# Second norm's statistics in two groups of eight tiles, with moved root, moved first rows and moved output-weight loads, in a fused transformer block

## The chip, the cores and the metric

The kernel runs on one core of one Trainium2 chip. The metric is the device time of one execution in microseconds (us), lower is better. The profile and the trace come from one execution that the hardware profiler recorded. Engines: PE (TensorE) multiplies matrices, DVE (VectorE) and ACT (ScalarE) do elementwise work, POOL is GpSimd, SP issues most of the DMAs.

## The reference

The input `x` is 64 x 32 x 256; three residual blocks follow each other. Cut to what matters here:

```python
x = x + xattn(ctx, ctx, layernorm(x), ...)       # one head over 257 context rows for each batch entry
x = x + linear_attn(layernorm(x), w_qkv, w_gate, w_out)   # 16 heads, elu+1, cumulative sums, gate
x = x + moe(layernorm(x), gate_w, w1, w2, w3)    # 8 experts, top 2
# layernorm(x) = (x - mean(x)) / sqrt(var(x) + 1e-5)
```

The second of the three layernorms, the one in front of the linear attention, is the one whose statistics the change regroups.

## The kernel before

The 2048 rows of `x` are 16 tiles of 128 rows (`NT = 16`, tiles 0 to 15), held in SBUF as `x_all` for the whole kernel. Each engine has its own hand-written instruction order, and semaphores join them. Four stages follow each other: cross attention (tiles one by one), linear attention (rounds of two tiles, `NR = 8`), routing, and the experts (39 tiles of gathered rows).

**Cross attention** is a software pipeline. `xstep(t)` on PE does, in this order: `scores(t)` (L511) of tile t against its context `ctx_t`, the transpose `tr(t + 2)` (L489), `pv(t - 1)` (L530 and L533) against `ctx_n`, the product `qk(t + 1)` (L499), the transposes of the probabilities `p_tr(t)` (L521, L522), `c_tr(t - 1)` (L543) and `proj(t - 2)` (L552). Below, "step t" is PE's `xstep(t)`, from the start of `scores(t)` to the start of the next step. For the same tile DVE takes the maximum `mx`, its negative `nmx` (L1133, L1135), after the exponential the reciprocal `rrs` and `p_last` (L1141, L1142), then `cn` of the tile before (L1151), the residual sum into `x_all` of the tile two back (L1158), the first norm's rows `xn` three ahead (L1104) and `bn_stats` of the new residual (L1075). ACT copies `xnT` (L836), takes the exponential `prob` (L852), then `qkT` (L844), `pT` (L860) and `cT` (L868). `p_tr(t)` needs `p_last` of tile t, which needs the exponential of tile t.

SP issues the loads in a fixed order. In front stand the weights, the constants, the four quarters of `x` and the loads of tiles 0 and 1; then `w_out` (1024 KB) and `gw` (8 KB) (L357, L358), which nothing reads before the linear attention and the routing; then, for each tile t from 2 on, `load(t, p)`: a piece of the linear attention's weights into `stage` (L347, waits until GpSimd has split piece t - 2), `ctx_t` (L327, waits for `scores(t - 2)`), `ctx_n` (L352, waits for `pv(t - 3)`) and the small `ctx_l` (L353). After tile 15 the first expert's weights follow (L364). GpSimd, tile by tile, adds a bias to `x_all` (L409), casts the stage's piece to `wa_hi` (L412) and subtracts to get `wa_lo` (L414).

**The second norm** needs, from `bn_stats` of each tile, a mean and a reciprocal root. `variance` (eight small DVE instructions, L1086 to L1096), `deviation` (the root on ACT, L818, which needs another activation table than the exponential and so brings a table load before it and one after it) and `inverse` (a DVE reciprocal, L1100) do this for a group of tiles at once. The first group is tiles 0 to 11 (`LN2_T = 12`): all three stand behind step 13's work and ahead of `mx` and the exponential of tile 14. The second group is tiles 12 to 15, in the first linear-attention round.

`a_lns(0)` on DVE writes the normalised rows `xn2` of tiles 0 and 1 (L1104); PE transposes them (`a_trs(0)`, L577), ACT and DVE make `xT_hi` and `xT_lo` (L893, L1199), and PE begins the linear attention (`a_qks`, L453 to L455) in between the last cross-attention steps. PE's order there is `xstep(14)`, `a_trs(0)`, `xstep(15)`, wait for all pieces split and for `w_out` and `gw`, `a_qks`. On DVE `a_lns(0)` stands behind all of `xstep(14)`, whose last parts wait for `proj(12)`. From there on the linear attention's rounds are the engines' own hand-written orders, chained by semaphores, and no instruction of them is touched except the width of the second group's small ones.

Of the kernel before, what the change touches and what calls it, by code (L numbers as in the profile page):

```python
# [16 lines left out]
P = 128  # L17
# [3 lines left out]
BT = P // T  # L21
NT = B // BT
# [81 lines left out]
def build(nc, ctx, a, out):  # L104
# [173 lines left out]
    FIRST_LN = (slice(0, NT // XQ), slice(NT // XQ, NT))  # L278
    LN2_T = NT - BT
    SECOND_LN = (slice(0, LN2_T), slice(LN2_T, NT))  # L280
# [37 lines left out]
    def _(sp):  # L318
# [36 lines left out]
        for t in range(2):  # L355
            load(t, t)
        sp.dma_start(w_out[:, :, :], a["w_out"].rearrange("(c p) n -> p c n", p=P)).then_inc(l_wo, 16)  # L357
        sp.dma_start(gw[:, :, :], a["gate"].rearrange("(c p) n -> p c n", p=P)).then_inc(l_wo, 16)  # L358
        for t in range(2, NT):
            load(t, t % 2)  # L360


        def load_expert(e):
# [86 lines left out]
    def _(pe):  # L450
# [278 lines left out]
        pe.wait_ge(s_split_lo, NPIECE)  # L729
        pe.wait_ge(l_wo, 32)  # L730
        wait(pe, a_lo, 1)
# [82 lines left out]
    def _(act):  # L814

        def deviation(n, ts, k):
            act.wait_ge(s_var, k + 1)
            act.activation(rstd[n][:, ts], rstd[n][:, ts], ACT.Sqrt, bias=eps[:, 0:1]).then_inc(s_sqrt, 1)  # L818
# [51 lines left out]
        def xstep(t, p):  # L870
            xT_ev(t + 2, p)
            if isinstance(t, int) and t == 0:
                deviation(0, FIRST_LN[1], 1)
            exp(t, p)
            qk_ev(t + 1, 1 - p)
            pT_ev(t, p)
            cT_ev(t - 1, 1 - p)

        for t in range(-2, LN2_T + 2):
            xstep(t, t % 2)  # L880
        deviation(1, SECOND_LN[0], len(FIRST_LN))
        for t in range(LN2_T + 2, NT - 1):
            xstep(t, t % 2)
# [185 lines left out]
    def _(dve):  # L1069
# [116 lines left out]
        NR = NT // 2

        def a_lns(r):
            if not valid(r, NR):
                return  # L1190
            wait(dve, a_tr, r)
            for s in range(2):
                normed(xn2[:, s, :], 2 * r + s, 1, a_ln)

# [391 lines left out]
```

## Time and profile before

| | us |
|---|---|
| median of 3 runs | 871.98 |
| lowest and highest | 870.95, 873.74 |
| the profiled execution | 874.67 |
| its span in the trace | 872.8 |

The span runs from the first to the last recorded instruction; 1.87 us of the profiled execution lie around it. A row of a timeline gives an instruction's start, its duration, its engine, line, operation and tiles, and in brackets how long the engine had been idle and what released it. The profile's PEclk is the granted TensorE clock, 1.0 for the full 2.4 GHz and 0.5 for 1.2 GHz.

### The profile page before, as it was taken

How to read it: one execution, taken by the hardware profiler on the slowest of the kernel's cores; microseconds unless marked ns; L12 is line 12 of the kernel's file. 1: busy time of each engine (PE TensorE's matmuls, PEld its weight loads, DVE VectorE, ACT ScalarE, POOL GpSimd, SP SyncE). 2: the span in 40 equal slices, each digit the busy share in tenths (PEclk: the TensorE clock that was granted, in tenths of full speed). 3: DMA queues.
4: the chain of work that ended last, by engine and by line, in shares of the span. 5: the costliest groups of instructions: out<-in, count | busy, mean ns of one | idle time of the engine just before them, and what ended most of it. 6: DMA issues, size and time to landing. Idle time of an engine off the chain costs nothing.

```text
span 872.8 us, 23910 instructions
## 1 busy us (share of the span) xinstructions
PE 800.7 (92%) x9166; PEld 693.0 (79%) x9166; DVE 642.8 (74%) x1044; ACT 556.3 (64%) x858; POOL 252.9 (29%) x149
## 2 busy tenths in 40 slices
PE   5899989999999999999753799999999999999994
PEld 4466578899989999897643688898888889889883
DVE  4344443757747576464766699999999999999991
ACT  2344547645646556373211689999999999999981
POOL 2344400000000000000000155555554655555551
PEclk8799999999999999998665799999999999999997
DMA  9999910000000000007262244554554455455442
GB/s 344 404 409 415 419 72 2 2 15 3 26 28 3 27 3 26 18 12 304 122 228 111 81 134 121 148 146 127 139 153 129 129 151 141 120 153 143 125 136 45
DMA packets 31769, 115.90 MB, mean 133 GB/s; under 512 B 4465, under 2 KB 11570, under 8 KB 26578
## 3 DMA queue, kind: packets, MB, share of 16 engines
q1 hardware_dynamic: 22834, 100.17, 31.9%
q0 software_dynamic: 8864, 14.69, 7.9%
q8 instruction: 56, 0.92, 0.4%
q14 instruction: 15, 0.12, 0.0%
HBM read 105.27 MB, written 9.57 MB: 132 GB/s over the span
## 4 chain that ended last, share of the span: by engine, by line
PE 83%; DVE 6%; DMA 4%; issue 2%; ACT 2%; SPq 1%; POOLq 0%; POOL 0%; DVEq 0%; ACTq 0%
PE ps L453 21%; PE ps L455 20%; PE ps L454 20%; PE ps L795 4%; PE ps L641 3%; PE ps L620 2%; PE ps L552 2%; PE ps L629 2%; PE ps L499 2%; PE ps L533 1%; DMA stage<-in_w_a 1%; PE ps L511 1%; DMA ctx_t<-in_ctxT 1%; PE ps L758 1%; PE ps L691 1%
## 5 line engine op out<-in xcount | busy, mean ns | idle before, releaser
L1433 DVE TENSOR_TENSOR w_lo<-w,w_hi 128x1024 fp32r<-128x1024 f32 x156 | 186.2, 1213 | 1.4 <-issue 1.4
L1000 ACT ACTIVATE w_hi<-w 128x1024 fp32r x156 | 161.0, 1057 | 10.1 <-DMA w<-in_w 9.0
L439 POOL DMA_INDIRECT out_x<-y_sb,slot_row x39 | 130.3, 3341 | 112.7 <-ACT y_sb L1032 112.7
L453 PE MATMUL ps<-w_hi,xh 128*128 128x512 f32 x312 | 127.0, 407 | 1.3 <-DVE xl L1519 1.3
L455 PE MATMUL ps<-w_hi,xl 128*128 128x512 f32 x312 | 123.0, 394 | 0.0
L454 PE MATMUL ps<-w_lo,xh 128*128 128x512 f32 x312 | 122.8, 393 | 0.0
L453 PE MATMUL ps<-xT_hi,wa_hi 128*128 128x256 f32 x384 | 111.7, 291 | 0.6 <-DVE kT L1215 0.6
L454 PE MATMUL ps<-xT_lo,wa_hi 128*128 128x256 f32 x384 | 107.5, 280 | 0.8 <-issue 0.8
L455 PE MATMUL ps<-xT_hi,wa_lo 128*128 128x256 f32 x384 | 107.4, 280 | 0.0
L428 POOL DMA_INDIRECT xs_sb<-xn_d,slot_row x39 | 68.0, 1743 | 105.5 <-PE ps L758 77.7
L1011 ACT ACTIVATE w_hi<-w_sb 128x1024 fp32r<-128x1024 f32 x78 | 82.7, 1061 | 24.6 <-PE ps L455 11.8
L453 PE MATMUL ps<-w_hi,hh 128*128 128x256 f32 x312 | 92.1, 295 | 2.9 <-DVE hl L1526 2.9
L1505 DVE TENSOR_TENSOR w_lo<-w_sb,w_hi 128x1024 fp32r<-128x1024 f32 x78 | 91.7, 1214 | 2.2 <-ACT w_hi L1011 2.2
L454 PE MATMUL ps<-w_lo,hh 128*128 128x256 f32 x312 | 89.0, 285 | 0.0
L455 PE MATMUL ps<-w_hi,hl 128*128 128x256 f32 x312 | 89.0, 285 | 0.0
L453 PEld LDWEIGHTS ps<-xT_hi,wa_hi 128*128 128x128 f32 x384 | 72.2, 188 | 2.9 <-issue 1.7
L454 PEld LDWEIGHTS ps<-xT_lo,wa_hi 128*128 128x128 f32 x384 | 72.1, 188 | 2.7 <-issue 2.7
L455 PEld LDWEIGHTS ps<-xT_hi,wa_lo 128*128 128x128 f32 x384 | 73.1, 190 | 0.0
L453 PEld LDWEIGHTS ps<-w_hi,xh 128*128 128x128 f32 x312 | 59.2, 190 | 13.4 <-DVE xl L1519 1.9
L455 PEld LDWEIGHTS ps<-w_hi,xl 128*128 128x128 f32 x312 | 59.3, 190 | 13.1
L899 ACT ACTIVATE neg<-ps 128x512 f32<-128x512 f32 x64 | 37.9, 593 | 49.7 <-PE ps L455 48.8
L454 PEld LDWEIGHTS ps<-w_lo,xh 128*128 128x128 f32 x312 | 59.4, 190 | 11.4
(200 smaller groups left out, 1716.3 us busy)
## 6 DMA issues: line engine op xcount, KB each, us to landing
w_sb<-in_w SPq DMA_DIRECT2D x78, 512.0 KB, 4.3
ctx_t<-in_ctxT SPq DMA_DIRECT2D x16, 1028.0 KB, 9.5
ctx_n<-in_ctxN SPq DMA_DIRECT2D x16, 1024.0 KB
w<-in_w SPq DMA_DIRECT2D x8, 2048.0 KB, 14.2
stage<-in_w_a SPq DMA_DIRECT2D x16, 256.0 KB, 9.1
x_all<-in_x SPq DMA_DIRECT2D x4, 512.0 KB, 9.6
out_x<-x_all POOLq DMA_DIRECT2D x8, 256.0 KB, 3.4
xn_d<-xn POOLq DMA_DIRECT2D x8, 256.0 KB, 3.0
```

What stands on the lines that cost most here:

```text
L428: pool.indirect_dma_start(xs_sb[:, :], None, xn_d, bass.IndirectOffsetOnAxis(slot_row[:, t:t + 1], 0)).then_inc(f_xs, 16)
L439: pool.indirect_dma_start(out, bass.IndirectOffsetOnAxis(slot_row[:, t:t + 1], 0), y_sb[:, :], None, compute_op=ALU.add).then_inc(f_st, 16)
L453: pe.matmul(dst, l_hi, r_hi, start=first, stop=False)
L454: pe.matmul(dst, l_hi, r_lo, start=False, stop=False)
L455: return pe.matmul(dst, l_lo, r_hi, start=False, stop=last)
L641: m = pe.matmul(ps[h * HD:(h + 1) * HD, 4 + b, (s * FC + c) * T:(s * FC + c + 1) * T], v_sb[rows, s, (2 * c + h) * HD:(2 * c + h + 1) * HD ...
L795: m = pe.transpose(ps[:, 4 + c // 4, (c % 4) * P:(c % 4 + 1) * P], h_sb[:, c * P:(c + 1) * P], ident)
L899: act.activation(neg[:, n % 2, :], ps[:, n % 4, :], ACT.Relu, scale=-1.0).then_inc(a_neg, 1)
L1000: act.activation(w_hi[:, c, :].rearrange("p (c n) -> p c n", c=DC), w13[:, bass.ds(e, 1), c % 2, :, c // 2 * 512:(c // 2 + 1) * 512].rearr ...
L1011: act.activation(w_hi[:, 4 + c, :], src, ACT.Copy).then_inc(f_dhi, 1)
L1433: dve.tensor_tensor(w_lo[:, c, :].rearrange("p (c n) -> p c n", c=DC), w13[:, bass.ds(e, 1), c % 2, :, c // 2 * 512:(c // 2 + 1) * 512].re ...
L1505: dve.tensor_tensor(w_lo[:, 4 + c, :], src, w_hi[:, 4 + c, :].bitcast(F32), ALU.subtract).then_inc(f_dlo, 1)
```

## The change

The group border moves from 12 to 8 tiles, so that both groups have 8. `variance` of the first group now stands on DVE behind step 9's work. The root stands on ACT inside `xstep(11)`, right behind the exponential of tile 11 (the twelfth) and ahead of `qk_ev(12)`. The reciprocal and `a_lns(0)` stand on DVE behind step 13's work and ahead of `mx` of tile 14; before, `a_lns(0)` stood behind step 14's work. On SP, the loads of `w_out` and `gw` move behind the loads of tile 15. PE's wait for these two loads goes; ACT's own wait for them, ahead of its first use of `w_out`, stays.

```diff
-    LN2_T = NT - BT
+    LN2_T = NT // 2
@@ SP
         for t in range(2):
             load(t, t)
+        for t in range(2, NT):
+            load(t, t % 2)
         sp.dma_start(w_out[:, :, :], a["w_out"].rearrange("(c p) n -> p c n", p=P)).then_inc(l_wo, 16)
         sp.dma_start(gw[:, :, :], a["gate"].rearrange("(c p) n -> p c n", p=P)).then_inc(l_wo, 16)
-        for t in range(2, NT):
-            load(t, t % 2)
@@ PE
         pe.wait_ge(s_split_lo, NPIECE)
-        pe.wait_ge(l_wo, 32)
@@ ACT
             exp(t, p)
+            if t == LN2_T + 3:
+                deviation(1, SECOND_LN[0], len(FIRST_LN))
             qk_ev(t + 1, 1 - p)
...
-        for t in range(-2, LN2_T + 2):
-            xstep(t, t % 2)
-        deviation(1, SECOND_LN[0], len(FIRST_LN))
-        for t in range(LN2_T + 2, NT - 1):
+        for t in range(-2, NT - 1):
             xstep(t, t % 2)
@@ DVE
         variance(1, SECOND_LN[0], x_bn)
-        inverse(1, SECOND_LN[0], len(FIRST_LN))
         for t in range(LN2_T + 2, NT - 1):
+            if t == NT - 2:
+                inverse(1, SECOND_LN[0], len(FIRST_LN))
+                dve.wait_ge(l_z, 32)
+                a_lns(0)
             xstep(t, t % 2)
...
-        dve.wait_ge(l_z, 32)
-        a_lns(0)
         a_lo_ev(0)
         xstep(NT - 1, 1)
```

SP's order behind the loads of tile 1, before (the names are the transfers' targets and sources):

```order
L352 DMA ctx_n_77<-in_ctxN 128x2048
L353 DMA ctx_l<-in_ctxL 4x256
L357 DMA w_out<-in_w_out 128x8x256
L358 DMA gw<-in_gate 128x2x8
L347 DMA stage<-in_w_a 128x512 [waits s_split_lo]
L327 DMA ctx_t<-in_ctxT 128x2056 [waits x_sc]
```

and SP's order behind the loads of tile 15, now:

```order
L352 DMA ctx_n_77<-in_ctxN 128x2048 [waits x_pv]
L353 DMA ctx_l<-in_ctxL 4x256
L361 DMA w_out<-in_w_out 128x8x256
L362 DMA gw<-in_gate 128x2x8
L365 DMA w_69<-in_w 128x4096
```

The two loads have moved past fourteen tiles' loads; tile 2's `stage` now follows tile 1's `ctx_l` directly.

ACT before, from `cT` at the end of its step 13 through the exponential of tile 14:

```order
L868 ACTIVATE cT<-ps 128x256 [waits x_out,x_ct]
L818 ACT_TABLE_LOAD
L818 ACTIVATE rstd_57<-rstd_57,eps 128x12 [waits s_var]
L852 ACT_TABLE_LOAD [waits x_pt]
L852 ACTIVATE prob,rs<-ps,nmx 128x257 [waits x_nmax]
L844 ACTIVATE qkT<-ps,c_qk 128x128 [waits x_sc,x_qk]
```

ACT now, from the exponential of tile 11 through that of tile 12:

```order
L852 ACTIVATE prob,rs<-ps,nmx 128x257 [waits x_pt,x_nmax]
L818 ACT_TABLE_LOAD
L818 ACTIVATE rstd_57<-rstd_57,eps 128x8 [waits s_var]
L844 ACTIVATE qkT<-ps,c_qk 128x128 [waits x_sc,x_qk]
L844 ACTIVATE qkT<-ps,c_qk 128x128
L860 ACTIVATE pT<-ps 128x256 [waits x_pv,x_pt]
L861 ACTIVATE pTl<-ps 4x128
L868 ACTIVATE cT<-ps 128x256 [waits x_out,x_ct]
L836 ACTIVATE xnT<-ps 128x256 [waits x_qk,x_tr]
L852 ACT_TABLE_LOAD [waits x_pt]
L852 ACTIVATE prob,rs<-ps,nmx 128x257 [waits x_nmax]
```

The first table load and the root now stand behind an exponential, and the second load stands ahead of the next one, with the copies of a step in between.

DVE before, from the end of step 13's work to `xT_lo` (`mean_54` and `rstd_57` are the second norm's, `xn_120` is `xn2`):

```order
L1075 BN_STATS bn_1_51<-x_all 128x6 [waits x_x1]
L1086 TENSOR_TENSOR mean_54<-bn_1_51 128x12 [waits x_bn]
...
L1096 TENSOR_TENSOR rstd_57<-rstd_57,sq 128x12 [waits s_part]
L1100 RECIPROCAL rstd_57<-rstd_57 128x12 [waits s_sqrt]
L1133 TENSOR_REDUCE mx<-ps 128x1 [waits x_sc,s_rstd]
...
L1158 TENSOR_TENSOR x_all<-ps,x_all 128x256 [waits x_bias,x_out]
L1075 BN_STATS bn_1_51<-x_all 128x6 [waits x_x1]
L1104 TENSOR_SCALAR xn_120<-x_all,mean_54,rstd_57 128x256 [waits l_z]
L1104 TENSOR_SCALAR xn_120<-x_all,mean_54,rstd_57 128x256
L1199 TENSOR_TENSOR xT_lo<-ps,xT_hi 128x512 [waits a_hi]
```

and DVE now, the same place:

```order
L1074 BN_STATS bn_1_51<-x_all 128x6 [waits x_x1]
L1099 RECIPROCAL rstd_57<-rstd_57 128x8 [waits s_sqrt]
L1103 TENSOR_SCALAR xn_120<-x_all,mean_54,rstd_57 128x256 [waits l_z,s_rstd]
L1103 TENSOR_SCALAR xn_120<-x_all,mean_54,rstd_57 128x256
L1141 TENSOR_REDUCE mx<-ps 128x1 [waits x_sc]
...
L1166 TENSOR_TENSOR x_all<-ps,x_all 128x256 [waits x_bias,x_out]
L1074 BN_STATS bn_1_51<-x_all 128x6 [waits x_x1]
L1202 TENSOR_TENSOR xT_lo<-ps,xT_hi 128x512 [waits a_hi]
```

The eight variance instructions have left this place (they stand ahead of `mx` of tile 10), and the reciprocal and the two `xn2` rows stand ahead of `mx` of tile 14.

## Rows read from the trace of the kernel before

**Rows 1.** The page: busy time of each engine.

```profile
PE 800.7 (92%) x9166; PEld 693.0 (79%) x9166; DVE 642.8 (74%) x1044; ACT 556.3 (64%) x858; POOL 252.9 (29%) x149
```

**Rows 2.** Stretches: engine busy times, granted clock, DMA share, GB/s.

```profile
24.00:28.00 4.00, 2.84 (x20) 1.64 (x22) 1.28 (x6) 2.75 (x7) 0.69 (x1) 0.50 1.10 362
92.00:96.00 4.00, 4.00 (x45) 2.45 (x38) 2.07 (x8) 1.24 (x5) 1.31 (x2) 1.00 1.02 421
```

**Rows 3.** Timeline of SP's queue in the opening: start, duration, line, target and source.

```profile
11.18 0.70 SPq L357 DMA_DIRECT2D w_out<-in_w_out  x1
11.93 11.36 SPq L358 DMA_DIRECT2D gw<-in_gate  x1
23.33 0.81 SPq L347 DMA_DIRECT2D stage<-in_w_a  x1
24.18 0.43 SPq L327 DMA_DIRECT2D ctx_t<-in_ctxT  x1
```

**Rows 4.** Timeline of PE in the opening: steps 0 to 3.

```profile
20.66 1.94 PE L511 MATMUL ps<-ctx_t,qkT 128*32 128x257 f32 x16 [0.81 <-ACT qkT L844]
...
34.70 1.07 PE L511 MATMUL ps<-ctx_t,qkT 128*32 128x257 f32 x16 [1.82 <-DMA ctx_t<-in_ctxT]
...
36.79 1.94 PE L533 MATMUL ps<-ctx_n,pT 128*32 128x256 f32 x16
...
41.77 1.08 PE L511 MATMUL ps<-ctx_t,qkT 128*32 128x257 f32 x16
```

**Rows 5.** The load of `ctx_t` for tile 14: issue on SP, and landing.

```profile
92.67 0.33 SPq L327 DMA_DIRECT2D ctx_t<-in_ctxT  x1
...
DMA to landing us min/median/max: 9.8/9.8/9.8
```

**Rows 6.** Timeline of all engines, step 13, an undisturbed one.

```profile
97.06 1.08 PE L511 MATMUL ps<-ctx_t,qkT 128*32 128x257 f32 x16
...
98.93 0.48 ACT L852 ACTIVATE prob<-ps,nmx 128x257 f32<-128x257 f32 x1
...
99.61 0.21 DVE L1142 TENSOR_SCALAR p_last<-con,prob 128x4 f32<-128x4 f32 x1
...
101.09 0.38 PE L521 MATMUL ps<-con,prob 128*128 128x128 f32 x2
...
101.29 0.62 ACT L844 ACTIVATE qkT<-ps,c_qk 128x128 f32<-128x128 f32 x2 [1.80 <-PE ps L499]
```

**Rows 7.** Timeline of all engines, step 14 and the first transposes behind it.

```profile
102.59 1.08 PE L511 MATMUL ps<-ctx_t,qkT 128*32 128x257 f32 x16
...
103.62 0.18 DVE L1086 TENSOR_TENSOR mean<-bn 128x12 f32<-128x12 f32 x1
...
104.58 0.17 DVE L1096 TENSOR_TENSOR rstd<-rstd,sq 128x12 f32<-128x12 f32 x1
104.79 0.30 ACT L818 ACTIVATE rstd<-rstd,eps 128x12 f32<-128x12 f32 x1 [0.34 <-DVE rstd L1096]
105.11 1.28 ACT L852 ACT_TABLE_LOAD   x1
105.12 0.23 DVE L1100 RECIPROCAL rstd<-rstd 128x12 f32<-128x12 f32 x1 [0.37 <-ACT rstd L818]
...
106.41 0.48 ACT L852 ACTIVATE prob<-ps,nmx 128x257 f32<-128x257 f32 x1
106.60 1.26 POOL L414 TENSOR_TENSOR wa_lo<-stage,wa_hi 128x512 f32 x1 [0.16 <-POOL wa_hi L412]
...
107.08 0.81 DVE L1142 TENSOR_SCALAR p_last<-con,prob 128x4 f32<-128x4 f32 x1
...
107.95 0.44 PE L521 MATMUL ps<-con,prob 128*128 128x128 f32 x2 [1.56 <-DVE p_last L1142]
...
110.48 0.72 DVE L1104 TENSOR_SCALAR xn<-x_all,mean,rstd 128x256 f32<-128x256 f32 x2
...
111.25 0.66 PE L577 MATMUL ps<-con,xn 128*128 128x128 f32 x4 [1.61 <-DVE xn L1104]
```

More of the change, by code:

```diff
@@ L1120, in _, with a_lns @@
             dve.tensor_scalar(bvb[:, ec, :], ones, bvc[:, ec:ec + 1], None, ALU.mult).then_inc(s_bvb, 1)
+        NR = NT // 2
+        def a_lns(r):
+            if not valid(r, NR):
+                return
+            wait(dve, a_tr, r)
+            for s in range(2):
+                normed(xn2[:, s, :], 2 * r + s, 1, a_ln)
         def ln(t, p):
@@ L1181, in _ @@
         variance(1, SECOND_LN[0], x_bn)
-        inverse(1, SECOND_LN[0], len(FIRST_LN))
         for t in range(LN2_T + 2, NT - 1):
+            if t == NT - 2:
+                inverse(1, SECOND_LN[0], len(FIRST_LN))
+                dve.wait_ge(l_z, 32)
+                a_lns(0)
             xstep(t, t % 2)
[L1186 to L1193, printed above, removed]
         def a_lo_ev(r):
```

## The prediction

> **What bounds the kernel now.** I read the page first: PE is busy for 92% of the span [rows 1], so an edit pays only where PE stands still or runs at the low clock. Then the stretches: in the cross attention the 16 DMA engines are full as well, at 421 GB/s [rows 2]. The timelines of SP and PE in the opening show who is late there, the landing of `ctx_t` shows how much room the transfers have at the end of the stage, and the timeline around step 14 shows where the second norm stops PE. T(t) is the start of step t on PE. An undisturbed step lasts 102.59 - 97.06 = 5.53 us [rows 6, 7].
>
> Two places lose time. In the opening SP's issue of `gw` is held for 11.36 us, from 11.93 to 23.29, and only then come `stage` and, at 24.18, `ctx_t` of tile 2 [rows 3]; PE waits 1.82 us for the latter and starts step 2 at 34.70 [rows 4]. Around step 14 PE waits 1.56 us for `p_last`, which waits for root, table load and exponential, and then 1.61 us for `xn2` [rows 7].
>
> Two things limit what an earlier opening can give. The transfers form one full stream: `ctx_t` of tile 14 lands at 92.67 + 9.8 = 102.47 [rows 5], and T(14) is 102.59. So in this kernel PE and the stream arrive at the end of the stage together, and from here on T(14) is the later of the two.
>
> **Part 1, the loads of `w_out` and `gw` go last.**
> The stream: 1024 KB less in front are 1.05 MB / 421 GB/s = 2.5 us, so `ctx_t` of tile 14 lands at about 99.98. The 8 KB of `gw` go in small packets; the stretch in which they are on the way moved 362 GB/s at a full share against 421 [rows 2], at most (421 - 362) x 4 us / 421 = 0.56 us. I count them at nothing and keep 0.56 us for the range.
> PE: `ctx_t` of tile 2 waits only for `scores(0)`, over at 22.60 [rows 4], so it can be issued 1.5 us sooner and has 2.5 us less ahead of it. It lands about 2.5 to 4 us sooner, and PE was ready 1.82 us before. T(2) becomes 32.88. Step 2 then lasted 41.77 - 34.70 = 7.07 us, since PE's clock had fallen behind that wait: eight `pv` products took 1.94 us [rows 4]. If the wait is gone I expect no fall: 7.07 - 5.53 = 1.54 us more. PE alone would reach step 14 at 32.88 + 12 x 5.53 = 99.2, and at 100.8 if the clock falls all the same.
> SP: the two issues now stand ahead of the expert's load at 101 us. If `gw` is held for 11.36 us again, this delays a load whose next successor waits for the linear attention's values anyway: nothing. `w_out` lands some 12 us behind its new issue near 98 and ACT first reads it behind the first attention round, tens of microseconds later. PE's wait for it falls away without a gain, since it had long been met.
>
> **Part 2, the variance of eight tiles ahead of `mx` of tile 10.** Eight instructions from 103.62 to 104.75, 1.13 us [rows 7], right behind `bn_stats`, where `mx` normally stands. So everything up to `p_last` slips by about 1.15 to 1.2 us. `p_last` is normally over at T + 2.76 and PE wants it at T + 4.03 [rows 6]: room for 1.27. Cost 0 to 0.1 us. The second group is 8 wide in place of 4; these instructions last as long at 12, nothing.
>
> **Part 3, the root and two table loads in steps 11 and 12.** Table load and root are 1.28 + 0.30 us [rows 7]. Behind an exponential ACT stands idle for 1.80 us, until `qk` is done [rows 6]: hidden, no cost. The second table load stands ahead of the exponential of tile 12, where ACT is free only at about T + 1.9, when that exponential would start. It pushes it by 1.28 us, against the same room of 1.27. `p_last` and `cn` come behind each other on DVE and `c_tr` wants `cn` soon: 0.1 to 0.3 us.
> The table load of step 14 ends at 105.11 + 1.28 = 106.39 and the exponential starts at 106.41 [rows 7]: a switch costs ACT 1.28 us here. The Trainium skill ("ScalarE: Activation LUTs", What ACT_TABLE_LOAD costs) states about 1.28 us for the load and 1.38 us of drain, 2.66 us for each switch. By that rule, which speaks against this change, the sum would be some 2.5 us smaller; the trace disagrees with it, by the 0.02 us just read.
>
> **Part 4, step 14 and the first rows.** From T(14) to `a_trs(0)` it took 111.25 - 102.59 = 8.66 us [rows 7]. Without both waits it is 8.66 - 1.56 - 1.61 = 5.5 us, and with PE's start latency behind them about 5.3: a gain of 3.2 to 3.4. What is late next: DVE now puts the reciprocal (0.23 us) and two rows (0.72) ahead of `mx` [rows 7]. They start at about 103.62 - 102.59 = T + 1.03, so `mx` starts at T + 2.0 and not right behind the scores at T + 1.2. `p_last` slips by 0.8 from T + 2.76 to T + 3.6, and PE wants it at about T + 3.7, as step 14 has one transpose less. With `cn` behind it this costs 0.1 to 0.3 us. One more thing can hit it: the `p_last` of 0.81 us instead of 0.21 ended where GpSimd's `wa_lo` (106.60 to 107.86) ended [rows 6, 7]. GpSimd's pieces move with the stream; `wa_lo` should start at 106.60 - 2.5 = 104.1, which is T + 4.1, half a microsecond behind `p_last`. I take 3.1 us for this part; the bounds are 3.4 and, with one full hit, 3.4 - 0.3 - 1.3 = 1.8.
> `ctx_t` of tile 15 comes 5.7 us behind that of tile 14, near 105.7, and `scores(15)` wants it near 100.0 + 5.3 + 0.6 = 105.9: just in time.
>
> **The sum.** PE alone reaches step 14 at 99.2 plus 0.2 to 0.4 for parts 2 and 3, about 99.6; the stream allows about 100.0. The stream decides, T(14) = 100.0, gain 2.6 us; parts 2 and 3 lie inside its slack. With part 4's 3.1 that is 5.7 us. Everything behind hangs on semaphores and on PE, and I see no clocked event that it could run into. The profiled execution goes from 874.67 to about 869.0 us (span 867.1); it lies 2.7 us above the median of 871.98, which goes to **866.3 us**. Bounds: 3.1 + 3.4 = 6.5 us (`gw`'s time counted), and 1.0 + 1.8 = 2.8 us where GpSimd hits `p_last` in steps 10, 12 and 14 or the clock falls in step 2. That is 865.5 to 869.2.
>
> **The rivals.**
> *GpSimd's subtraction meets `p_last`.* If `wa_lo` stands at T + 3 to T + 4 in steps 10, 12 and 14, where `p_last` now comes late, each meeting costs up to the rest of its 1.26 us. Two in front make PE's path 99.6 + 2 x 1.1 = 101.8, a gain of 0.8 us at T(14), and one in step 14 leaves 1.9: 2.7 us in all, **869.3 us**; one or two hits give 867 to 868.5. For it: it happened in step 14 [rows 7]. Against it: with the shift that I expect `wa_lo` starts behind T + 4. Chance 0.16. The Trainium skill ("SBUF — State Buffer", Who interferes with whom) states this as a lock between the two engines, which the second to come waits out whole; the trace's one case agrees.
> *The opening gives nothing.* The issue that is held is the next one in the queue, whichever it is, so tile 2's transfers start as late as now. PE then keeps its old T(14), plus 0.3, and part 4 alone gives 2.8 us: **869.2 us**. Against it: less is queued in front of it. Chance 0.08.
> *A table switch holds ACT for twice its load.* At 2 x 1.28 us the first switch with its root overruns the gap by 2.56 + 0.30 - 1.80 = 1.1 us, the second pushes tile 12 by 1.3 us more. Less 0.4 us of slack 2.0 us are lost at T(14), and 3.7 us stay: **868.3 us**. Against it: 0.02 us between load and exponential. Chance 0.03. It is what the rule of the Trainium skill named in part 3 would do.
> *The time is given back.* A later stage waits for something that does not move with PE, such as the experts' weights: **872 us**. Against it: their issues wait for the attention's own semaphores. Chance 0.09.
> *Slower: the clock.* The new, smaller waits in steps 10 to 14 come in a row, and PE enters the attention's first round at 1.2 GHz, as it did in the opening (0.50 in the stretch from 24 to 28 [rows 2]). Each microsecond there costs half a microsecond. The gain of 5.7 is gone after 11.4 us at the low level; at 18 us of it, the end is 9.0 - 5.7 = 3.3 us later, **875.3 us**. Against it: the two larger waits of now left the clock at 1.0. Chance 0.04.
>
> **How the numbers follow.** Forecast 0.60. A measurement can tell about 0.3% from no change, which is 2.6 us, a time of 869.4. Faster by more: the forecast, nearly all of the first rival and half of the second and third, 0.79. Within: the fourth and the rest, 0.17. Slower: 0.04. The range for 8 in 10 reaches from the low bound less the spread of the runs, 864.6, to just beyond the two rivals at 869.2 and 869.3, 869.9.
>
> **What would show it.** SP: no issue of 11 us in front, `ctx_t` of tile 2 near 22.7. PE: step 2 at 32.9 and 5.5 us long at clock 1.0; step 14 near 100.0, with a wait for `ctx_t` there or in steps 12 and 13; `a_trs(0)` 5.3 to 5.7 us later and without a wait for `xn2`. ACT: `qkT` in step 11 not late, the exponential of tile 12 near T + 3.2. I am wrong if `p_last` shows 0.8 us or more in several steps, if step 2 still waits, or if the distance from `a_trs(0)` to the end changes by over 1 us.

## The result, and the profile after

The kernel now takes 870.85 us, the median of 22 runs (865.08 to 877.78). The kernel before, run in turn with it, takes 874.31 us (22 runs), so the ratio is 0.9952, with a 95% interval of 0.9929 to 0.9976: 4.2 us faster, between 2.1 and 6.2. The forecast was 5.7 us faster and 866.3 us. The sign is right and the time is not: 870.85 lies above the upper end of the range, 869.9. Of the miss of 4.55 us, 2.3 lie in the level (the 871.98 from which I counted was the median of three runs, low against 874.31) and 2.2 in the gain, 3.5 between the two medians (4.2 by the ratio) in place of 5.7. Medians here and below are over all runs, while a ratio leaves out runs that lie over 1.5% above the fastest of their kernel.

The profiled execution took 870.45 us, span 868.6. The opening is as forecast on SP. Behind the loads of tile 1 stand `stage` and `ctx_t` of tile 2 (start, duration, line, transfer), in place of [rows 3]:

```profile
11.53 0.40 SPq L353 DMA_DIRECT2D ctx_l<-in_ctxL  x1
20.37 0.33 SPq L347 DMA_DIRECT2D stage<-in_w_a  x1
22.83 0.33 SPq L327 DMA_DIRECT2D ctx_t<-in_ctxT  x1
...
98.90 3.88 SPq L362 DMA_DIRECT2D gw<-in_gate  x1
```

Nothing is held for 11 us; the issue of `gw`, now at 98.90, is held for 3.88 and delays only an expert's load. On PE, against [rows 4]:

```profile
26.66 0.45 PE L522 MATMUL ps<-con,prob 128*128 128x128 f32 x2 [1.55 <-DVE p_last L1150]
...
27.15 1.08 PE L512 MATMUL ps<-ctx_t,qkT 128*32 128x257 f32 x16
...
32.07 1.07 PE L512 MATMUL ps<-ctx_t,qkT 128*32 128x257 f32 x16 [0.22 <-issue]
...
37.57 0.64 PE L512 MATMUL ps<-ctx_t,qkT 128*32 128x257 f32 x8
```

T(2) is 32.07 and step 2 lasts 5.50 us, without a wait for `ctx_t`. The stretches (columns as in [rows 2]) show why step 1 is short too, 4.92 us: the granted clock is 0.81 and then 1.00 where it had been 0.50 and then 0.78.

```profile
24.00:28.00 4.00, 2.44 (x25) 1.50 (x23) 1.48 (x7) 3.20 (x8) 1.00 (x3) 0.81 1.03 418
28.00:32.00 4.00, 3.85 (x39) 2.35 (x33) 1.67 (x6) 1.53 (x6) 1.59 (x2) 1.00 1.03 411
```

The new work in step 11, between the exponential and `qkT`, costs nothing, and in step 12 the second table load pushes the exponential as forecast:

```profile
84.77 1.28 ACT L818 ACT_TABLE_LOAD   x1
...
86.06 0.30 ACT L818 ACTIVATE rstd<-rstd,eps 128x8 f32<-128x8 f32 x1
...
86.55 0.62 ACT L844 ACTIVATE qkT<-ps,c_qk 128x128 f32<-128x128 f32 x2 [0.18 <-PE ps L500]
...
89.77 1.28 ACT L852 ACT_TABLE_LOAD   x1
91.06 0.48 ACT L852 ACTIVATE prob<-ps,nmx 128x257 f32<-128x257 f32 x1
91.11 1.27 POOL L415 TENSOR_TENSOR wa_lo<-stage,wa_hi 128x512 f32 x1 [0.16 <-POOL wa_hi L413]
...
91.74 0.66 DVE L1150 TENSOR_SCALAR p_last<-con,prob 128x4 f32<-128x4 f32 x1
...
92.46 0.33 PE L522 MATMUL ps<-con,prob 128*128 128x128 f32 x1 [0.41 <-DVE p_last L1150]
```

The last three rows are something I had given 0.16: `p_last` meets GpSimd's `wa_lo`, 0.66 us in place of 0.21, and PE waits 0.41. It happens in step 10 too (`p_last` 0.70, PE 0.24). The meeting alone costs nothing: in steps 3 to 8 of this trace `p_last` is met as well and lasts 0.61 to 1.23 us, but it starts at T + 2.5, PE does not wait and the steps stay at 5.52 to 5.54 us. Step 8 starts at 65.21:

```profile
67.75 1.23 DVE L1150 TENSOR_SCALAR p_last<-con,prob 128x4 f32<-128x4 f32 x1
```

It costs where the moved work has made `p_last` late, at T + 3.1 to T + 3.9. So it is in step 14, against [rows 7]:

```profile
99.60 1.08 PE L512 MATMUL ps<-ctx_t,qkT 128*32 128x257 f32 x16
...
100.52 0.18 DVE L1099 RECIPROCAL rstd<-rstd 128x8 f32<-128x8 f32 x1
...
100.74 0.74 DVE L1103 TENSOR_SCALAR xn<-x_all,mean,rstd 128x256 f32<-128x256 f32 x2
...
102.67 1.26 POOL L415 TENSOR_TENSOR wa_lo<-stage,wa_hi 128x512 f32 x1 [0.16 <-POOL wa_hi L413]
102.71 1.25 DVE L1150 TENSOR_SCALAR p_last<-con,prob 128x4 f32<-128x4 f32 x1
...
104.01 0.44 PE L522 MATMUL ps<-con,prob 128*128 128x128 f32 x2 [0.62 <-DVE p_last L1150]
...
105.54 0.60 PE L578 MATMUL ps<-con,xn 128*128 128x128 f32 x4
```

`a_trs(0)` starts at 105.54, 5.71 us earlier than in [rows 7], and does not wait. Up to here the forecast held to 0.1 us, though not by its own working: T(14) is 2.99 earlier (2.6 forecast), and the step from there 2.72 shorter (3.1 forecast).

From `a_trs(0)` to the end it took 763.06 us in place of 761.55. So the span is 4.2 us shorter and not 5.7. The lead stays at 5.6 to 5.8 us for 185 us; then PE stands still and the profile shows nothing that it waits for ("issue"). The kernel after, and the same place before:

```profile
290.29 0.27 PE L621 MATMUL ps<-qT,kT 64*32 64x32 f32 x9 [1.42 <-issue]
```

```profile
294.64 0.27 PE L620 MATMUL ps<-qT,kT 64*32 64x32 f32 x9 [0.19 <-issue]
```

Behind it the lead is 4.4 us. It shrinks to 2.7 and less where the routing begins. Before, then after:

```profile
419.81 1.49 PE L641 MATMUL ps<-att,v_sb 32*64 32x32 f32 x128
```

```profile
417.08 2.06 PE L642 MATMUL ps<-att,v_sb 32*64 32x32 f32 x128
```

From the first experts, at 501 us, it is 4.15 us again and stays there.

### The profile page after: what moved, and what is told of

It reads as the page before. It is cut to its first block, busy times and chain, and to the rows that moved or that the text cites. A ratio compares the mean times of both kernels' runs of the same rounds, so it can differ in the third digit from the quotient of the medians.

```text
span 868.6 us, 23910 instructions
## 1 busy us (share of the span) xinstructions
PE 801.3 (92%) x9166; PEld 694.6 (80%) x9166; DVE 647.7 (75%) x1044; ACT 556.0 (64%) x858; POOL 248.7 (29%) x149
## 4 chain that ended last, share of the span: by engine, by line
PE 87%; DVE 6%; issue 3%; ACT 2%; DMA 2%; POOLq 0%; SPq 0%; DVEq 0%; ACTq 0%
PE ps L454 22%; PE ps L456 21%; PE ps L455 21%; PE ps L795 4%; PE ps L642 3%; PE ps L621 2%; PE ps L553 2%; PE ps L630 2%; PE ps L512 1%; PE ps L500 1%; PE ps L534 1%; PE ps L758 1%; PE ps L692 1%; PE ps L747 1%; PE ps L531 1%
## 5 line engine op out<-in xcount | busy, mean ns | idle before, releaser
L440 POOL DMA_INDIRECT out_x<-y_sb,slot_row x39 | 126.1, 3234 | 116.8 <-ACT y_sb L1031 116.8
L454 PEld LDWEIGHTS ps<-w_hi,xh 128*128 128x128 f32 x312 | 59.2, 190 | 13.4 <-DVE xl L1520 1.9
```

The costliest lines, as they stand in the source:

```text
L440: pool.indirect_dma_start(out, bass.IndirectOffsetOnAxis(slot_row[:, t:t + 1], 0), y_sb[:, :], None, compute_op=ALU.add).then_inc(f_st, 16)
L454: pe.matmul(dst, l_hi, r_hi, start=first, stop=False)
```

## Experiments

Each run has a trace, and one place in it is read for all. T(2) and T(14) are starts of steps on PE, "a" is the start of `a_trs(0)`, and "rest" is from there to the end of the span. T(2), T(14), "a" and "rest" are read from one trace per line, so each is one draw.

| kernel | us, median (runs) | ratio to before, 95% | T(2) | T(14) | a | rest |
|---|---|---|---|---|---|---|
| before | 874.31 (22) | | 34.70 | 102.59 | 111.25 | 761.55 |
| before_again | 871.96 (1) | | 33.02 | 101.35 | 110.1 | 760.01 |
| before_3 | 874.92 (1) | | 33.12 | 102.31 | 110.5 | 762.56 |
| before_4 | 872.21 (1) | | 33.73 | 101.31 | 110.2 | 760.23 |
| before_5 | 872.62 (1) | | 33.15 | 102.01 | 109.9 | 760.88 |
| after | 870.85 (22) | 0.9952 (0.9929 to 0.9976) | 32.07 | 99.60 | 105.54 | 763.06 |
| after_again | 871.36 (12) | 0.9946 (0.9915 to 0.9978) | 33.08 | 102.46 | 107.7 | 760.25 |
| after_3 | 871.01 (1) | | 30.02 | 98.80 | 103.8 | 765.37 |
| after_4 | 867.96 (1) | | 29.25 | 97.93 | 103.0 | 763.13 |
| after_5 | 872.01 (1) | | 34.16 | 102.02 | 107.2 | 762.99 |
| after_6 | 868.67 (12) | 0.9933 (0.99 to 0.9966) | 30.96 | 98.87 | 103.9 | 762.29 |
| loads_only | 871.57 (12) | 0.9968 (0.9933 to 1.0004) | 31.75 | 98.07 | 106.8 | 761.44 |
| norm_only | 870.46 (12) | 0.9946 (0.9916 to 0.9976) | 32.94 | 102.17 | 107.2 | 760.89 |
| norm_2 | 874.40 (1) | | 34.99 | 102.72 | 107.8 | 764.84 |
| gw_last | 870.69 (1) | | 32.0 | 100.9 | 109.6 | 759.29 |
| wout_last | 874.03 (1) | | 33.22 | 104.68 | 113.7 | 758.48 |
| hidden_all | 867.99 (12) | 0.9905 (0.988 to 0.9929) | 33.2 | 100.06 | 105.1 | 760.8 |
| hidden_2 | 867.78 (12) | 0.9957 (0.992 to 0.9995) | 33.03 | 101.26 | 106.3 | 759.91 |
| pool_phase | 868.24 (6) | 0.9921 (0.9891 to 0.9951) | 34.52 | 101.69 | 106.7 | 761.37 |
| hidden_phase | 869.05 (12) | 0.9929 (0.9898 to 0.9959) | 31.9 | 98.88 | 103.9 | 762.08 |

The runs fall into groups, each on one chip, with the kernel before run beside it: after_again, loads_only, norm_only and hidden_all (its median 874.92, 35 runs); before_again, gw_last, pool_phase and hidden_phase (875.73, 17 runs); after_3, before_3, wout_last and norm_2 (872.48, 1 run); before_4, before_5, after_4 and after_5 (870.54, 1 run); hidden_2 and after_6 (873.08, 23 runs). These are five chips. before_again to before_5 are the kernel before itself, after_again to after_6 the changed kernel, norm_2 and hidden_2 repeat norm_only and hidden_all.

### The two halves of the change, each alone

loads_only is the kernel before with the two loads last; norm_only is the changed kernel with the two loads in front as before, still without PE's wait for them.

```diff
 # loads_only, against the kernel before (norm_only moves the two loads back in the changed kernel)
-        sp.dma_start(w_out[:, :, :], ...).then_inc(l_wo, 16)
-        sp.dma_start(gw[:, :, :], ...).then_inc(l_wo, 16)
         for t in range(2, NT):
             load(t, t % 2)
+        sp.dma_start(w_out[:, :, :], ...).then_inc(l_wo, 16)
+        sp.dma_start(gw[:, :, :], ...).then_inc(l_wo, 16)
@@ PE
-        pe.wait_ge(l_wo, 32)
```

> The kernel before with its loads of w_out and gw moved behind tile 15's and PE's wait for them gone; the second norm as before. If the parts add up, step 14 starts 1.82 + 1.54 us (wait and low clock of step 2) + 0.8 us (step 1 at the full clock) = about 4.2 us earlier, at 98.4 to 98.5, provided that the transfers don't bind; if the stream of transfers binds as the prediction had it, step 14 starts near 100.0. Step 14 itself stays at about 8.7 us, so a_trs(0) comes near 107.1 (or 108.6). Ratio 0.9953 (or 0.997). Theory B (given back later) expects a smaller return: rest of the span longer by 1 us.

> The changed kernel with w_out and gw loaded in front as before. Opening as before: step 2 at 34.7, 7.07 us long. The costs of the moved norm: in the changed kernel steps 10, 12 and 14 lost 0.53, 0.69 and 0.62 us to a late p_last that also met GpSimd's subtraction. Here GpSimd stands some 1 us earlier against PE, so that the meetings may differ: I expect 0.1 to 1.0 us in each. a_trs(0) then comes at 111.25 - 3.4 + 0.6 + (0.2 to 1.6) = 108.7 to 110.1. Ratio 0.997 to 0.9985.

> The changed kernel with the two loads in front, second trace. In its first trace PE ran into the stream from step 9 on (landings at 0.0 us ahead of the scores, steps of 5.8 us), and step 14 to a_trs(0) took 5.03 us, without the 0.6 us of p_last that the changed kernel shows. If the stream hides the lateness of steps 10 and 12 here, a_trs(0) comes at 106.5 to 108.0 again and step 14 at 5.0 to 5.3 us.

In loads_only the steps from 3 on last 5.53 us and T(14) is 98.07, while both waits around step 14 stay. PE's waits from 30 to 108 us (line, releaser, us in total, times, longest):

```profile
PE ps L577 <- DVE xn L1103: 1.6, 1, 1.6
PE ps L521 <- DVE p_last L1141: 1.6, 1, 1.6
```

norm_only has them gone and waits for the transfers (steps 10 to 13 last 5.81 to 5.84 us in place of 5.53); from T(14) to `a_trs(0)` it takes 5.04 us:

```profile
PE ps L510 <- DMA ctx_t<-in_ctxT: 2.0, 4, 1.3
```

So the loads act on T(14) and the norm on the way from there, as the forecast had it, and the stream is what the loads relieve. The norm's moved work costs at T(14) too where the stream runs ahead: from T(2) to T(14) it took 67.53 us in the changed kernel's first trace and 66.32 in loads_only, by the longer steps 10 and 12. Half by half the timing says less: 0.9968 (an interval that takes in no change) and 0.9946, with intervals that overlap; norm_2 gave a T(14) and a step 14 like norm_only's (102.72 and 5.04), yet a rest 4 us longer. The timings do not show which half carries more.

### Which of the two loads it is

In gw_last only `gw` goes behind the loop, in wout_last only `w_out`; the rest is the kernel before, without PE's wait for them.

```diff
 # gw_last
         sp.dma_start(w_out[:, :, :], ...).then_inc(l_wo, 16)
-        sp.dma_start(gw[:, :, :], ...).then_inc(l_wo, 16)
         for t in range(2, NT):
             load(t, t % 2)
+        sp.dma_start(gw[:, :, :], ...).then_inc(l_wo, 16)
 # wout_last
-        sp.dma_start(w_out[:, :, :], ...).then_inc(l_wo, 16)
         sp.dma_start(gw[:, :, :], ...).then_inc(l_wo, 16)
         for t in range(2, NT):
             load(t, t % 2)
+        sp.dma_start(w_out[:, :, :], ...).then_inc(l_wo, 16)
```

> The kernel before, with gw alone behind tile 15's loads and w_out still in front (PE's wait for both gone). Theory small packets: it was gw's many small packets that held SP for 11.36 us and cost the stream more than its 8 KB. Then SP issues tile 2's stage near 20.8 to 21.5, and ctx_t of tile 2 lands 1 to 2.9 us sooner than 34.66, at 31.8 to 33.7, though w_out is in front. Rival, full queue: the issue behind w_out is held whichever it is. Then tile 2's stage is issued near 23 again and its ctx_t lands at 34.0 to 34.7.

> The kernel before, with w_out alone behind tile 15's loads and gw still in front. Theory small packets: gw's issue holds SP again, by 8 us or more, up to 20 us or later, since it was held for 10.8 and 11.4 us with w_out before it and the hold went with gw alone. The stream has 2.5 us less in front: ctx_t of tile 2 lands at 30.5 to 32, ahead of PE, and step 14 starts at 98.0 to 99.5. Rival, full queue: it was the bytes in flight that held it; without w_out the hold is under 5 us.

SP's timeline in gw_last, then in wout_last:

```profile
10.83 0.38 SPq L357 DMA_DIRECT2D w_out<-in_w_out  x1
19.94 2.34 SPq L347 DMA_DIRECT2D stage<-in_w_a  x1
22.73 0.33 SPq L327 DMA_DIRECT2D ctx_t<-in_ctxT  x1
```

```profile
10.53 0.38 SPq L357 DMA_DIRECT2D gw<-in_gate  x1
19.29 0.33 SPq L347 DMA_DIRECT2D stage<-in_w_a  x1
19.66 0.43 SPq L327 DMA_DIRECT2D ctx_t<-in_ctxT  x1
```

That `gw`'s own small pieces hold the queue was my theory, and it fell: alone in front, its issue takes 0.38 us. An issue is held where it stands behind `w_out` and behind all that was queued before: `gw` for 11.36 us [rows 3], or `stage` for 2.34 in gw_last. In gw_last `ctx_t` of tile 2 goes out at 22.73, as early as in the changed kernel (22.83), so `gw`'s hold cost the kernel before 1.45 us there, by one trace of each; what stays are `w_out`'s bytes, and PE waits for `ctx_t` four times, 1.8 us in all.

wout_last did what no theory of mine had: the transfers run 3.8 to 4.7 us ahead of PE, and yet step 14 starts at 104.68, later than in any trace of the kernel before. Its waits on PE in front of step 14, and two of the nine places (PE, then DVE):

```profile
PE ps L489 <- DVE xn L1103: 4.5, 9, 1.0
```

```profile
88.50 0.44 PE L489 MATMUL ps<-con,xn 128*128 128x128 f32 x2 [0.38 <-DVE xn L1103]
...
94.52 0.44 PE L489 MATMUL ps<-con,xn 128*128 128x128 f32 x2 [0.45 <-DVE xn L1103]
```

```profile
87.62 0.83 DVE L1103 TENSOR_SCALAR xn<-x_all,mean,rstd 128x256 f32<-128x256 f32 x1
93.57 0.90 DVE L1103 TENSOR_SCALAR xn<-x_all,mean,rstd 128x256 f32<-128x256 f32 x1
```

DVE's `xn`, 0.41 us where it is not met, lasts 0.83 and 0.90 here and 0.52 to 1.45 in steps 3 to 13. The pieces of the split arrive early, so GpSimd's `wa_lo` begins early in the step, and there it meets `xn` instead of `p_last`. These steps last 5.6 to 6.6 us.

### The changed kernel again, and the kernel before again

> The changed kernel, unchanged. In its first trace PE's first transposes of the linear attention (a_trs(0)) stand 5.71 us earlier than before (105.54 against 111.25), but the span ends only 4.2 us earlier: 1.2 us go in one gap in PE's instruction supply near 290 us. Theory A, chance: the way from a_trs(0) to the end differs from run to run by 1 to 2 us in either direction and has nothing to do with the change. Then a_trs(0) comes at 105.5 again within 0.4 us, the rest of the span (763.1 us in that trace, 761.6 before) comes out elsewhere, within 2 us, and the ratio of many runs goes toward 1 - 5.7/874 = 0.9935. Theory B, given back: the rest is again near 763.1, the gap of 1.4 us stands again near 290, and the ratio stays at 0.9952.

> The kernel before, unchanged, for a second trace of it. In its first trace step 14 starts at 102.59, a_trs(0) stands at 111.25 and 761.55 us follow it. The unchanged second trace of the changed kernel had 107.7 at a_trs(0) in place of 105.5. If the front of the cross attention varies from run to run as much as that, a_trs(0) here lies between 109 and 113; if it is fixed, at 111.0 to 111.5. The rest stays within 760 to 763 us, as in all five traces so far (759.9 to 763.1), whatever a_trs(0) is.

after_again has T(14) at 102.46, no better than the kernel before, with the same meeting. DVE and GpSimd around step 5:

```profile
50.86 1.21 DVE L1103 TENSOR_SCALAR xn<-x_all,mean,rstd 128x256 f32<-128x256 f32 x1
```

```profile
50.65 1.27 POOL L415 TENSOR_TENSOR wa_lo<-stage,wa_hi 128x512 f32 x1 [0.17 <-POOL wa_hi L413]
```

before_again waited for `ctx_t` from step 2 on, with 5.70 us to a step. One trace of a kernel is thus one draw: in the changed kernel T(2) runs from 29.25 to 34.16 and T(14) from 97.93 to 102.46 (97.93 and 102.02 on one and the same chip). Four more traces of the changed kernel and three of the kernel before followed:

> The changed kernel once more, for a third trace. Theory phase: what differs between its traces is where GpSimd's instructions stand against DVE's. In the first trace they met only the late p_last of steps 10, 12 and 14 (a_trs(0) at 105.5), in the second they met xn in steps 3 to 9 (a_trs(0) at 107.7). So a_trs(0) lies at 105 to 108; the steps longer than 5.6 us are those with an xn or a p_last of over 0.45 us, or with a landing less than 0.2 us ahead of the scores. Rival, something outside the front: then a_trs(0) stays at 105.5 or 107.7 to within 0.3 us and the rest differs by over 2 us.

> The kernel before, third trace. The first two have a_trs(0) at 111.25 and 110.1. Theory phase: GpSimd comes later against PE here, since the stream has little lead, and meets nothing but tile 14's p_last; so the spread is small, a_trs(0) at 109.8 to 111.5. Together with the other traces of the two kernels the mean gain in the front is then about 4 us and not 5.7, as the time measured over many runs says.

> Fourth trace of the changed kernel. Chance: a_trs(0) at 103.5 to 108, the rest at 761.5 plus or minus 2 us, so below 762 as often as above. If the rest depends on the front, the rest is 762.5 to 764.

> As for the fourth trace: a_trs(0) at 103.5 to 108; the rest 761.5 plus or minus 2 us by chance, 762.5 to 764 if it depends on the front.

> Fourth trace of the kernel before. Chance: a_trs(0) at 110 to 111.5, the rest at 761.4 plus or minus 2 us. If the rest depends on the front (0.4 us more for each us earlier, the slope over the 14 traces so far), the rest is 759.5 to 761.5.

> As for the fourth trace: a_trs(0) at 110 to 111.5; the rest 761.4 plus or minus 2 us by chance, 759.5 to 761.5 if it depends on the front.

> The changed kernel, sixth trace and third timing. a_trs(0) at 103 to 108; the rest 760 to 765. The mean of its five traces against five of the kernel before gives a gain of 5.0 us at a_trs(0) and 3.0 us over the span, the timings gave 4.2 and 4.7: ratio 0.993 to 0.997.

The six traces of the changed kernel fall into two kinds. In after_3, after_4 and after_6 the front is quick (T(2) 29.3 to 31.0), the stream cannot follow and decides, and PE waits for `ctx_t`. In after, after_again and after_5 the front is slower (32.1 to 34.2), the stream is ahead, and GpSimd meets DVE. PE's waits in after_6, and then in after:

```profile
PE ps L512 <- DMA ctx_t<-in_ctxT: 1.1, 4, 0.4
```

```profile
PE ps L522 <- DVE p_last L1150: 1.5, 4, 0.6
```

after_6 has step 14 in the order of the forecast, with `wa_lo` behind `p_last`:

```profile
98.87 1.08 PE L512 MATMUL ps<-ctx_t,qkT 128*32 128x257 f32 x16 [0.35 <-DMA ctx_t<-in_ctxT]
...
103.91 0.60 PE L578 MATMUL ps<-con,xn 128*128 128x128 f32 x4
```

```profile
102.95 1.27 POOL L415 TENSOR_TENSOR wa_lo<-stage,wa_hi 128x512 f32 x1 [0.16 <-POOL wa_hi L413]
```

`wa_lo` starts at T + 4.08 (T + 4.1 forecast), behind a `p_last` of 0.21 us that ends at T + 2.9 (T + 3.6 forecast), and the way to `a_trs(0)` is 5.04 us (5.56 forecast).

### The new work out of `p_last`'s way

hidden_all puts the variance, the reciprocal and the first rows into DVE's steps where it waits for `proj`, and loads the exponential's table at the end of ACT's step 11 with a dummy instruction, so that neither `mx` nor an exponential slips.

```diff
 # hidden_all, against the changed kernel: ACT's step, then DVE's step
             cT_ev(t - 1, 1 - p)
+            if t == LN2_T + 3:
+                act.activation(dummy[:, :], eps[:, 0:1], ACT.Exp)
@@
             norm(t - 1, 1 - p)
+            if t == LN2_T + 2:
+                variance(1, SECOND_LN[0], x_bn)
+            if t == NT - 3:
+                inverse(1, SECOND_LN[0], len(FIRST_LN))
+                dve.wait_ge(l_z, 32)
+                a_lns(0)
             x1(t - 2, p)
@@
-        variance(1, SECOND_LN[0], x_bn)
-            if t == NT - 2:
-                inverse(1, SECOND_LN[0], len(FIRST_LN))
-                dve.wait_ge(l_z, 32)
-                a_lns(0)
```

> The changed kernel with its three costs moved into idle time: the variance stands in DVE's idle time between cn and the residual of step 10, the reciprocal and the first rows in that of step 13, and one exponential of a constant on ACT behind step 11's last copy pulls the second table load ahead of step 12. Theory late p_last: the waits of 0.24, 0.41 and 0.62 us in steps 10, 12 and 14 go and with them the longer steps (6.06 and 6.22 instead of 5.53): a_trs(0) comes 0.5 + 0.7 + 0.6 = 1.8 us earlier than in the changed kernel, at 103.7, ratio 0.9952 - 0.0021 = 0.993. Rival, the stream of transfers: it landed tile 14's context at 98.3 in the changed kernel, 1.3 us ahead of PE, so of the 1.2 us in front all fits, but if its slack is smaller PE waits for ctx_t in steps 13 or 14 and a_trs(0) stays above 104.5.

> The version with variance, reciprocal, first rows and table load in idle places, again. If its advantage is real, the ratio is 0.989 to 0.993 and the median 2 to 4 us below that of the changed kernel beside it; a_trs(0) at 103.5 to 105.5. If it was chance, the ratio is 0.994 to 0.996.

From T(14) to `a_trs(0)` it takes 5.04 us in both, and PE waits for `p_last` in neither, though GpSimd meets it here too: in hidden_all in steps 3 to 7 and 12 (up to 1.28 us), in hidden_2 in steps 10 and 12 among others (1.22 and 1.10 us). With `mx` in its old place it comes early enough for that. ACT at the end of step 11 of hidden_all shows the load hidden, with the dummy behind it:

```profile
89.36 1.28 ACT L882 ACT_TABLE_LOAD   x1
90.65 0.20 ACT L882 ACTIVATE dummy<-eps 128x1 f32<-128x1 f32 x1
```

By the medians it was 3.4 us below the changed kernel beside it (867.99 against 871.36) and then 0.9 us (867.78 against 868.67); by the ratios it was better the first time (0.9905 against 0.9946) and worse the second (0.9957 against 0.9933). Over both, 24 runs of each, the means differ by 1.6 us with a standard error of 1.2, and by 0.8 with 1.0 over the runs that the ratios keep: a gain in time is not shown.

### GpSimd held behind `p_last`

pool_phase is the changed kernel with GpSimd's loop written out and the cast of piece t behind `p_last` of tile t - 1; hidden_phase is hidden_all with the same.

```diff
 # pool_phase, in GpSimd's loop over t
             pool.wait_ge(l_stage[p], 16 * (t // 2) + 16)
+            if t >= 3:
+                pool.wait_ge(x_plast, t)
             pool.tensor_copy(hi_all[:, piece], stage[:, p, :]).then_inc(s_split_hi, 1)
```

> The changed kernel with GpSimd's cast and subtraction of piece t held, from piece 3 on, until p_last of tile t-1 is done (its loop is written out for this). DVE's xn and p_last can then not meet them. Theory lock: the waits of PE for p_last (0.24, 0.41, 0.62 us) shrink to what the lateness alone costs, 0 to 0.15 us, and no xn or p_last lasts over 0.45 us. Steps 10, 12, 14: 5.55 to 5.7, 5.6 to 5.8, 5.3 to 5.6 to a_trs(0), which comes at 104.3 to 104.8 where the opening is that of the changed kernel's first trace. Rival: the lateness itself is the cost; then the waits stay at 0.2 to 0.6 us. Risk: GpSimd holds the stage's buffer longer, so that the stream falls back and PE waits for ctx_t in the last steps. Ratio 0.9935 to 0.995.

> Both: the variance, the reciprocal and first rows and the table load in idle time, and GpSimd held behind p_last. No step but the first two has a wait beyond that of start latency; steps 3 to 14 last 5.53 us, a_trs(0) comes at T(2) + 12 x 5.53 + 5.3, which is 103.7 with T(2) at 32.07. In the run with the hidden places alone steps 11 and 13 still lasted 5.83 and 5.74 us. Ratio 0.990 to 0.9915. If the stream binds in its place (its period was 5.65 to 5.8 us where it did), PE waits for ctx_t and a_trs(0) lies at 104.5 to 105.

GpSimd's cast now starts behind `p_last`, which keeps its 0.21 us:

```profile
105.14 0.61 POOL L413 CAST wa_hi<-stage 128x512 fp32r<-128x512 f32 x1 [3.45 <-DVE p_last L1149]
```

```profile
104.79 0.21 DVE L1149 TENSOR_SCALAR p_last<-con,prob 128x4 f32<-128x4 f32 x1
```

`p_last` starts at T + 3.10 here and at T + 3.11 in the changed kernel's first trace, equally late. The step 14 of pool_phase is 5.04 us, against 5.94, so the whole excess there came with the meeting, and the lateness by itself does not make PE wait. T(14) gains nothing, 101.69. The front of this trace was slow (T(2) 34.52), and steps 11 to 13 last 5.8 us, though the transfers land over 1 us ahead: the hold makes GpSimd's next instruction late too, its bias addition into `x_all`, and this meets `xn` in steps 11 and 13 (0.68 us in place of 0.41, PE waits 0.23 each time), while step 12 has the late exponential. In hidden_phase (T(14) 98.88) it is the stream that sets steps 11 to 14, and PE waits 1.1 us for `ctx_t`. Their ratios, 0.9921 (0.9891 to 0.9951) and 0.9929 (0.9898 to 0.9959), overlap the intervals of the kernels without the hold: no gain in time is shown.

## Why the prediction was wrong in time and right in sign

Two steps failed above all: the level, taken from three runs, and the rest behind `a_trs(0)`, put at nothing. The means of the traces, five of the kernel before and six of the changed one, against the forecast's sum:

| term | forecast | before, mean | after, mean | gain |
|---|---|---|---|---|
| T(14) | 2.6 | 101.9 | 99.95 | 2.0 |
| T(14) to `a_trs(0)` | 3.1 | 8.5 | 5.2 | 3.2 |
| rest | 0 | 761.05 | 762.85 | -1.8 |
| span | 5.7 | 871.4 | 868.0 | 3.4 |

**The level** was the largest miss in the number. The step was "it lies 2.7 us above the median of 871.98, which goes to 866.3": three runs stood for the kernel. Over 22, 35, 17 and 23 runs its median is 874.31, 874.92, 875.73 and 873.08. A gain of 5.7 us from 874.31 would have been 868.6 us, inside the range, which I had widened for the spread of the runs at its lower end alone.

**Part 1** was right in its mechanism (loads_only: T(14) 98.07, no wait for `ctx_t`). "T(2) becomes 32.88" was 32.07 in the first trace, and its means are 33.5 before and 31.6 after. I had the clock recover in step 2 and overlooked that it could be up in step 1, whose length is 4.92 us where the clock is granted and up to 8.6 where it is not (clock 0.50 from 24 to 32 us in after_5); which one comes varies from run to run. (The row of 1.94 us that the forecast read as eight `pv` products has sixteen.) **"The stream decides, T(14) = 100.0"** holds in three traces of six, with 97.9 to 98.9, and fails in three. In the first, `ctx_t` of tile 14 was issued at 88.99 and landed 9.3 us later at 98.3, 1.3 ahead of PE: since each load waits for PE's scores of two tiles back, the stream moved by more than the bytes it lost. The trace I counted from was also 0.7 us later at T(14) than the mean of its kernel.

**Parts 2 and 3** were right: ACT's `qkT` waits for `qk` as before, and where GpSimd does not meet `p_last` the cost is the forecast's. Step 10 is 5.57 us in pool_phase (5.53 in step 9; 0 to 0.1 forecast), and step 12 is 5.78 in after_again and after_5 (5.53 on either side; 0.1 to 0.3 forecast). In after_6, where the stream sets the step, both hide in it: 5.85 and 5.83 against 5.79 and 5.92 for steps 11 and 13. A table switch costs ACT 1.28 us (exponential at 91.06 behind a load of 89.77 + 1.28). The rival with twice the load did not occur. That was the rule of the Trainium skill ("ScalarE: Activation LUTs", What ACT_TABLE_LOAD costs), 2.66 us a switch; the runs disagree with it.

**Part 4** came out right in its size (3.2 against 3.1), in part by luck: the bare way is 5.04 us and not the forecast's 5.56 (its "start latency" of 0.2 us stands on no row; 8.66 less both waits is 5.5), the meetings gave some of it back, and the way before is 8.5 in the mean and not 8.66. It was wrong in one step: "`wa_lo` should start at T + 4.1, half a microsecond behind `p_last`". It does so where the stream decides (T + 4.08 in after_6), and starts at T + 3.07 in the first trace, where the stream ran ahead. The rival to which I gave 0.16, GpSimd's subtraction meeting `p_last`, occurred in part: in three steps of the first trace, where 5.53 us was exceeded by 0.53 in step 10 and by 0.69 in step 12, and 0.9 in step 14 (5.94 against pool_phase's 5.04). In after_again and after_5 the meeting in step 10 cost 0.88 and 0.89 us (6.41 and 6.42), and those in steps 11 and 13, where `p_last` is early, nothing. The late exponential alone is 0.25 of the 0.69 in step 12. So a hit priced at 1.1 in front cost 0.4 to 0.9, and only on a late `p_last`. The forecast called step 14 the trace's one case; [rows 7] is the one that could cost, while the same trace shows `p_last` of 0.33, 0.46 and 0.58 us in steps 6 to 8, at no cost. The two steps of my forecast hung on the same quantity, the lead of the stream, and I took them as independent. When it is nothing, PE waits for the stream; when it is 1 to 3 us, `p_last` is met; when it is about 4, `xn` is met, a case I had not seen at all. The Trainium skill ("SBUF — State Buffer", Who interferes with whom) states the lock that the second engine waits out; the traces agree, as `p_last` at 102.71 lasted 1.25 us and ended with `wa_lo`.

**"Everything behind hangs on semaphores and on PE"**, with a rest put at no change, was wrong by 1.8 us in the mean (standard error 0.8). PE's waits in the rest, those for instructions included, add up to about the same, 45.6 us on average before and 45.8 after, so no stage is seen to wait longer for something that did not move, and the rival "the time is given back" is not it as I put it. What varies from trace to trace is the clock. The plainest place is the end of the linear attention and the beginning of the routing, from PE's pause near 405 us on. The same work of PE there, in before_3 and then in wout_last:

```profile
405.80:422.60 16.80, 16.55 (x147) 14.18 (x151) 7.55 (x17) 5.03 (x9) 0.00 (x0) 0.57 0.79 335
```

```profile
409.30:419.20 9.90, 9.65 (x142) 8.39 (x147) 6.80 (x14) 5.04 (x9) 0.00 (x0) 1.00 1.01 430
```

It takes 16.8 us at a granted clock of 0.57 and 9.9 us at 1.00. The shortest rest of all traces is that of wout_last, 758.48, and the longest that of after_3, 765.37, where this piece took 16.9 us. In the mean it takes 13.4 us before and 14.0 after, 0.6 of the 1.8 us.

Later, in the 60 us that begin 370 us behind `a_trs(0)`, when the experts begin, the granted clock goes from 0.90 to 0.97, and the rest is longest where it is lowest (correlation 0.83 over the 20 traces, for the one of seven stretches that shows it best). For norm_2 and wout_last, with rests of 764.84 and 758.48 us, one row each:

```profile
477.80:537.80 60.00, 54.05 (x292) 46.21 (x293) 52.45 (x56) 48.08 (x61) 22.73 (x10) 0.90 0.40 118
```

```profile
483.70:543.70 60.00, 58.89 (x335) 51.17 (x336) 57.55 (x62) 53.76 (x68) 25.89 (x12) 0.97 0.40 112
```

The changed kernel's mean clock there is 0.928 and the kernel before has 0.934, which is 0.35 us of full-clock time less in the 60 us. The line through the 20 traces (1.4 us of rest for each such microsecond) would make that 0.5 us; it may count in part what is told above. The first pair's gap in PE's supply of instructions, 1.42 us against 0.19, is another part of that pair's difference, and the odd one of the two is the 0.19: at this place the other four traces of the kernel before have 0.72 to 1.38 us.

Does an earlier `a_trs(0)` itself make the rest longer, or did the six draws fall so? Over all 20 traces the rest falls by 0.34 us for each microsecond that `a_trs(0)` is later (correlation -0.56), but that mixes chips. Eighteen of the traces are from five known chips. Taken chip by chip the rest falls by 0.53 us for each microsecond (standard error 0.09, correlation -0.87), and the slope has this sign on each of the five; without wout_last it is 0.40. So chance is unlikely: of what is won in front, a third to a half is given back behind (1.8 of 5.2 us in the means). That is a correlation. By what way an earlier start lowers the clock or lengthens the rest stays open, and no run changed the clock or the supply by themselves.

## What to carry to other kernels

Read several traces of the kernel before and take the level from many runs before counting a gain of a few microseconds: the start of one step, T(14), varied here by 4.5 us between executions of one kernel, as much as the change brings. Compare traces of one chip with each other, and do not count time that is won in front as won at the end: the 5.2 us at `a_trs(0)` were 3.4 over the span. Where a transfer stream, GpSimd and DVE share a stage, ask for the stream's lead as one quantity, since it sets both who waits and which instructions meet; both too little and too much of it cost time. A meeting of two engines costs only where the instruction that is met has no time to spare before its reader. Taking away waits at one place, as the norm's regrouping does, held in every trace (8.5 to 5.2 us in the mean, and 5.9 at most), while the earlier start that the moved loads bring came and went with the draw.

## What the runs showed of the hardware

- A short DVE instruction pays for a long one on GpSimd whatever its size: in the traces shown `p_last`, 128x4 and 0.21 us alone, took 1.25, and `xn`, 0.41 alone, 1.21, each ending within 0.2 us of the end of a `wa_lo` of 1.26 or 1.27.
- SP's issue of an 8 KB transfer took 0.38, 3.88 or 11.36 us, by what was queued ahead of it and not by its own shape.
- PE stands still at some places for nothing that the profile shows, for a time that differs between executions: 0.19 to 1.42 us near 290 us, and 1.50 to 2.51 us near 405 us, at the same instruction in all 20 traces.
- In the opening of the changed kernel step 1 lasts 4.92 us with the clock up and up to 8.6 at the low level. Near 405 us the same work of PE takes 9.9 us at a clock of 1.00 and 16.8 at 0.57.
